# Feed-forward: who makes the low part of w_back, VectorE or GpSimd

### Which function is being tuned?

```python
logits = x_flat @ w_router.T
probs = softmax(logits); top_idx = argmax(probs); top_weight = probs[top_idx]
h = einsum('nd,ehd->enh', x_flat, w_fc)              # 2 experts, 512 -> 2048
a = square(where(h >= 0, h, 0.5 * h))
expert_out = einsum('enh,edh->end', a, w_proj)       # 2048 -> 512
out = einsum('end,en->nd', expert_out, mask * top_weight)
x = x + tanh(g_ffn[0]) * out
```

### What was edited?

GpSimd makes the low part of w_back in the feed-forward too. Its loop now goes by turns: `b_lo(t)`, and then one half (512 elements) of a front, two fronts ahead. VectorE no longer has `back_low(t)` in its turn. The mixture of experts later keeps VectorE for its backs.

```diff
@@ VectorE, the loop over FFN_M turns
                 if t in KEY_AT:
                     normalise_key(KEY_AT.index(t))
-                back_low(t)
                 dve.wait_ge(s_ah, t + 1)
                 dve.tensor_tensor(a_lo[t % 2], hidden_cols(t), a_hi[t % 2].bitcast(F32), ALU.subtract).then_inc(s_al, 1)
@@ GpSimd
-            for i in range(FC_AT + 1, Q_AT + 2):
-                front_half(i, 0)
-                front_half(i, 1)
+            for second in range(2):
+                front_half(FC_AT + 1, second)
+            for t in range(FFN_M):
+                pool.wait_ge(s_bh, t + 1)
+                pool.tensor_tensor(b_lo[:, t % 2, :], b_raw[t % 4], b_hi[:, t % 2, :].bitcast(F32), ALU.subtract).then_inc(s_blo, 1)
+                if t >= 1:
+                    front_half(FC_AT + 2 + (t - 1) // 2, (t - 1) % 2)
+            front_half(Q_AT + 1, 1)
             pool.wait_ge(s_xn, 2 * TOK)
```

### Where does the old version spend its time?

How to read it: one execution, slowest core, us unless ns; L and a number is a source line. 1 busy time by engine, 2 the same in 40 slices (tenths; PEclk the granted TensorE clock), 3 DMA queues, 4 the chain that set the end, 5 groups by cost and what they waited for, 6 DMA issues and landing times.

```text
span 579.6 us, 8794 instructions; the slowest of 8 cores (573.4 to 579.6 us)
## 1 busy us (share of the span) xinstructions
PE 539.6 (93%) x3012; PEld 429.3 (74%) x3012; DVE 416.5 (72%) x664; ACT 345.8 (60%) x660; POOL 365.8 (63%) x256
## 2 busy tenths in 40 slices
PE   6888989988888999978999998989999999999997
PEld 3355634333587999866788887778999999999996
DVE  1777998978479878976888788855565555655564
ACT  2887666677456656545758686644545545455451
POOL 0669999898045464544586868507676776767761
PEclk8989999989999999999899999999999999999999
DMA  8273334431264777552224312124544654554540
GB/s 235 72 165 89 102 92 99 91 118 48 80 191 182 249 252 249 189 182 74 74 79 140 130 54 109 38 74 146 189 186 171 209 191 151 212 183 170 194 146 36
DMA packets 26444, 81.72 MB, mean 141 GB/s; under 512 B 3121, under 2 KB 5313, under 8 KB 26274
## 3 DMA queue, kind: packets, MB, share of 16 engines
q1 hardware_dynamic: 25808, 80.47, 42.7%
q10 hardware_dynamic: 594, 0.71, 0.5%
HBM read 80.01 MB, written 1.16 MB: 140 GB/s over the span
## 4 chain that ended last, share of the span: by engine, by line
PE 44%; DVE 6%; issue 3%; ACT 2%; POOL 1%; DVEq 0%; ACTq 0%
PE bank L273 42%; PE bank L710 1%; DVE p_lo L1402 1%; DVE arena L1369 1%; DVE nb L1358 1%; DVE k_parts L1329 0%; ACT f_hi L831 0%; DVE bn L1119 0%; PE bank L688 0%; POOL f_lo L1476 0%; ACT p_hi L1067 0%; DVE rr L1365 0%; ACT xn_hi L859 0%; ACT bank L1035 0%; DVE arena L1344 0%
## 5 line engine op out<-in xcount | busy, mean ns | idle before, releaser
L1476 POOL TENSOR_TENSOR f_lo<-f_raw,f_hi 128x512 fp32r<-128x512 f32 x124 | 183.7, 1501 | 124.6 <-ACT f_hi L831 124.6
L273 PE MATMUL bank<-xn_hi,f_hi 128*128 128x256 f32 x472 | 133.3, 283 | 1.8 <-POOL f_lo L1476 1.1
L273 PE MATMUL bank<-xn_hi,f_lo 128*128 128x256 f32 x472 | 133.3, 283 | 0.0
L273 PE MATMUL bank<-xn_lo,f_hi 128*128 128x256 f32 x472 | 132.5, 283 | 0.0
L273 PE MATMUL bank<-b_hi,k_parts 128*128 128x512 f32 x304 | 107.3, 394 | 6.2 <-DVE k_parts L1276 5.6
L1115 DVE TENSOR_TENSOR b_lo<-arena,b_hi 128x512 fp32r<-128x512 f32 x76 | 81.7, 1075 | 41.4 <-ACT b_hi L837 41.3
L273 PEld LDWEIGHTS bank<-xn_hi,f_hi 128*128 128x128 f32 x472 | 90.3, 191 | 7.0 <-issue 1.7
L273 PEld LDWEIGHTS bank<-xn_lo,f_hi 128*128 128x128 f32 x472 | 89.9, 191 | 2.7
L273 PEld LDWEIGHTS bank<-xn_hi,f_lo 128*128 128x128 f32 x472 | 90.3, 191 | 0.0
L1228 DVE TENSOR_TENSOR_SCAN arena<-bank,arena 128x512 f32<-128x512 f32 x64 | 73.2, 1204 | 8.4 <-ACT bank L953 7.9
L831 ACT ACTIVATE f_hi<-f_raw 128x1024 fp32r<-128x1024 f32 x70 | 73.4, 1053 | 0.1
(11 more groups left out here) (213 smaller groups left out, 1039.7 us busy)
## 6 DMA issues: line engine op xcount, KB each, us to landing
arena<-w_back SPq DMA_DIRECT2D x46, 512.0 KB, 4.8
f_raw<-w_gu SPq DMA_DIRECT2D x44, 512.0 KB, 4.1
f_raw<-w_fc SPq DMA_DIRECT2D x16, 512.0 KB, 6.1
f_raw<-w_kv SPq DMA_DIRECT2D x8, 512.0 KB, 7.5
arena<-bc_dram SPq DMA_DIRECT2D x16, 256.0 KB, 4.7
arena<-rk_dram SPq DMA_DIRECT2D x8, 512.0 KB, 6.1
f_raw<-w_q SPq DMA_DIRECT2D x8, 512.0 KB, 4.8
arena<-bc_dram SPq DMA_DIRECT2D x16, 128.0 KB, 5.1
```

The source lines that it names most:

```text
L273: ins = pe.matmul(out, w, m, start=first and n == 0, stop=last and n == len(terms) - 1)
L1476: ins = pool.tensor_tensor(lo[:, n], f_raw[:, i % RAWS, n], hi[:, n].bitcast(F32), ALU.subtract)
```

### What were the times without the change?

| | |
|---|---|
| Median of 3 runs | 583.47 us (583.11 to 592.92) |
| Profiled execution | 581.48 us, span 579.6 us on the slowest core (6) |
| Busy over the span | TensorE 93%, VectorE 72%, ScalarE 60%, GpSimd 63% |
| Chain that ended last | TensorE 44%, VectorE 6%, issue 3%, ScalarE 2%, GpSimd 1% |
| GpSimd, w_fc and w_gu halves and the like (line 1476) | 124 instructions, 183.7 us, 1501 ns each |
| VectorE, b_lo (line 1115) | 76 instructions, 81.7 us, 1075 ns each |

### Did it help?

New time over old: 1.020, so slower.

The changed kernel takes 594.49 us (median of 4 runs, 593.53 to 595.90), the kernel before 583.29 us in the same set: ratio 1.020, 95% interval 1.0171 to 1.0230, so 11.2 us slower. The profiled execution took 593.53 us; its slowest core is core 4 (span 591.7 us).

What follows compares the result with a forecast made beforehand. The prediction took TensorE as the feed-forward's limit, made to wait in even turns by GpSimd's new order. A 13 us loss less 2 us of early idle time made 11 us slower: 594 us, range 585 to 602 us.

Steps and rivals of the forecast that it cites:

- TensorE is the limit of the stage, and VectorE's subtractions lie on no binding wait in most of it: Feed-forward: TensorE busy in every whole slice from 180 us on, so removing VectorE's 30.6 us wins at most early idle time.
- The chain is 0.9 us too long with 1.4 us for each GpSimd instruction: Even feed-forward turns: b_hi, then two GpSimd instructions, end about 203.9; hidden(t+2) starts 0.9 us late against 2.82 us queued.
- It comes 15 times: 13 us: Feed-forward: the late start of hidden(t+2) comes once in two turns, about 15 times, costing 13 us.
- The early idle time goes, 2 us back: Early feed-forward, near 170 us: TensorE's idle time shrinks without VectorE's w_back subtractions, counted as a 2 us gain.
- the 2.9 us on core 6: TensorE's idle time in the ten-us slice near 170 us, the most that removing VectorE's subtractions could win.
- The whole sum: Whole kernel: 13 us lost in even turns minus 2 us of early idle time won, 11 us slower.
- GpSimd has room in the odd turns: Odd feed-forward turns have slack: GpSimd's 5.6 us in two turns fit into the 6.5 us these then last.
- The way to the other side: Feed-forward: 1.2 us per GpSimd instruction, chain at most 0.5 us late, mostly hidden, early stalls vanish: 582 us; no separate chance.

### Why was the prediction right in the whole and off in its terms?

**The main cause.** The kernel became 11.2 us slower (583.29 to 594.49) because in every even turn TensorE's next product, hidden(t+2), came to wait for project(t-2) through three engines: ScalarE's rounding of b_hi(t), GpSimd's b_lo(t), and GpSimd's half of the w_fc front standing behind it. TensorE has two products of about 2.8 us together queued meanwhile (hidden(t+1) and project(t-1)); the chain is longer, and a two-turn period grew from 5.64 to 6.48 us. Shown: with the half put ahead of b_lo in even turns and all the same instructions, the kernel took 583.28 us, 0.9985 of the kernel before; with the same swap in odd turns it took 594.08 us.

**TensorE is the limit of the stage, and VectorE's subtractions lie on no binding wait in most of it.** Right. With them on GpSimd and the half put first in even turns, VectorE is rid of some 30 us and the time is that of the kernel before, ratio 0.9956 to 1.0014. But TensorE was not busy in every slice from 180 us to the end: between 240 and 252 us of the kernel before it waited three times for VectorE, 2.08 us together (core 4). The sum left this out.

**The chain is 0.9 us too long with 1.4 us for each GpSimd instruction.** Right in mechanism and nearly in size: a regular period grew by 0.84 us. The two instructions took 2.53 us together in the loop shown (201.97 to 204.50) instead of 2.8, but two gaps between engines, of 0.08 and 0.05 us, came on top. The trace shows only 0.57 us of the 0.84 as TensorE's idle time. The rest lies around the wait. Matmuls of 512 columns that follow each other start some 0.23 us apart, but the last one ahead of the wait counts as busy for 0.39 us, which hides 0.16 us; and the first one after it lasts 0.39 us where its like lasts 0.28, which is 0.11 us more. So the time lost per turn pair is read from period to period, not from the wait column.

**It comes 15 times: 13 us.** Somewhat too much: 14 fronts hang on the even turns, and TensorE waited 14 times. The last twelve are the regular ones, one in every two turns. From the first of them to the last, the starts of the same two hidden products are, on core 4 before and then after:

```profile
179.91 0.28 PE L273 MATMUL bank<-xn_hi,f_hi 128*128 128x256 f32 x1
...
242.40 0.28 PE L273 MATMUL bank<-xn_hi,f_hi 128*128 128x256 f32 x1
```

```profile
185.12 0.39 PE L273 MATMUL bank<-xn_hi,f_hi 128*128 128x256 f32 x1 [0.57 <-POOL f_lo L1475]
...
257.58 0.39 PE L273 MATMUL bank<-xn_hi,f_hi 128*128 128x256 f32 x1 [0.57 <-POOL f_lo L1475]
```

These 11 periods took 62.49 us before and 72.46 us after: 10.0 us more, on a mean of the eight cores 9.8 us.

**The early idle time goes, 2 us back.** This step failed. From hidden(0) to the first regular wait the stage did not become shorter but longer: by 5.3 us on core 4, on a mean of the eight cores by 3.9 us (2.6 to 5.3). What the prediction read as VectorE's did go: before, TensorE waited on core 4 for activation parts that VectorE made only behind the keys and b_lo, and after the change no such wait is left.

```profile
174.49 1.79 DVE L1255 SCALAR_TENSOR_TENSOR keys<-keys,gqk,arena 128x512 f32<-128x512 f32 x1
176.20 1.77 DVE L1115 TENSOR_TENSOR b_lo<-arena,b_hi 128x512 fp32r<-128x512 f32 x1
...
178.45 0.47 PE L273 MATMUL bank<-b_hi,k_parts 128*128 128x512 f32 x1 [1.35 <-DVE k_parts L1276]
```

Of the 2.9 us on core 6, which the prediction counted, only 1.51 us were of this kind; the other 1.42 us stood behind a load of w_back, for which ScalarE's b_hi waited 4.00 us there.

What the prediction left out is that the new order holds up the fronts at the start of the stage too. GpSimd had made the two halves for hidden(4) in one go; now they stand behind b_lo(1) and b_lo(2) (core 4 after):

```profile
163.66 1.29 POOL L1538 TENSOR_TENSOR b_lo<-arena,b_hi 128x512 fp32r<-128x512 f32 x1 [2.73 <-ACT b_hi L837]
164.92 1.74 POOL L1475 TENSOR_TENSOR f_lo<-f_raw,f_hi 128x512 fp32r<-128x512 f32 x1
166.62 1.27 POOL L1538 TENSOR_TENSOR b_lo<-arena,b_hi 128x512 fp32r<-128x512 f32 x1
167.85 1.25 POOL L1475 TENSOR_TENSOR f_lo<-f_raw,f_hi 128x512 fp32r<-128x512 f32 x1
...
169.16 0.39 PE L273 MATMUL bank<-xn_hi,f_hi 128*128 128x256 f32 x1 [2.50 <-POOL f_lo L1475]
```

No load is waited for in these rows. This first wait was 2.48 to 2.52 us on all eight cores, and hidden(4) came some 2.25 us later than before. The second wait took 2.05 us on core 4, up to 177.11, and 0.32 to 1.08 us on the others. On core 4 a late load of w_back stood behind it:

```profile
173.84 0.63 ACT L837 ACTIVATE b_hi<-arena 128x512 fp32r<-128x512 f32 x1 [2.57 <-DMA arena<-w_back]
```

The granted clock came on top. On core 4 it fell to 0.50 (1.2 GHz) from 178 to 181 us, just after the second wait; on the other seven cores it did so for some 3 us after the first wait. Before, it was 1.00 on all cores from 160 to 190 us, and so it was with the half put first in even turns. The stretch on core 4 after, busy us of TensorE, its weight loads, VectorE, ScalarE and GpSimd, then the clock:

```profile
178.00:181.00 3.00, 3.00 (x12) 2.71 (x12) 0.92 (x2) 0.38 (x1) 1.98 (x2) 0.50 0.33 71
```

A hidden and a project product here took 4.45 us where they take 2.82. From 160 to 190 us TensorE was busy 24.8 us on core 4, against 28.1 before.

**The whole sum.** On a mean of the eight cores the start cost 3.9 us and the regular waits 9.8 us; the end of the stage gave back 1.3 us (two waits for VectorE, 1.91 us on core 4, are gone there, and one of 0.78 us for GpSimd's b_lo is new). That is 12.3 us by the traces of one execution each, and 11.2 us in the medians. The forecast was 13 - 2 = 11. So the chain of the even turns was foreseen, but that the sum came so close was luck: the regular waits cost some 3 us less than forecast, and the start cost 3.9 us where 2 us were to come back. The start's loss hangs on the same order: with the half put first in even turns that stretch takes 26.3 us on a mean of the eight cores, as before (26.2), where the changed kernel takes 30.0.

**GpSimd has room in the odd turns.** Right: in the loop shown it still waits 1.00 us and 0.29 us for b_hi in a period of 6.48 us. With the half put first in even turns it does two halves and two b_lo in 5.64 us, and that is about all that it can do.

**The way to the other side: 1.2 us an instruction, lateness hidden by queued work, and early stalls that vanish.** The first came nearly true: 1.27 us an instruction in the loop shown, 1.36 us on a mean of the stage. But none of the lateness was hidden, and the early stalls grew.

### What carries over to other kernels?

An engine that runs two streams in one order ties them together: whatever stands behind an instruction inherits its wait, here the wait for a buffer that TensorE itself must free. Before moving work to an engine with idle time, follow the longest loop through the new order (release, rounding, each queued instruction, start of the consumer) and compare it with the work queued on the limiting engine; idle share says nothing of that. Do it for the first turns by themselves too: here they cost 3.9 of 12.3 us and were forecast as a gain. Where two orders do the same work, put first the one whose consumer comes first.

### What did the runs show of the hardware?

GpSimd and VectorE hindered each other here when both read two operands from SBUF. In the changed kernel GpSimd's subtraction of 512 elements took 1.29 us beside VectorE's PSUM work. With the subtraction of b_lo left on VectorE and only the wait for b_hi put into GpSimd's order, GpSimd's half took 1.82 us when VectorE's subtraction of 0.69 us began 0.05 us ahead of it. VectorE's multiplication of the keys took between 0.73 and 1.74 us in the changed kernel, on a mean 1.26 us where it was 1.06 (core 4). The Trainium skill (SBUF — State Buffer, "Who interferes with whom") says that a DVE instruction with two SBUF inputs contends with a GpSimd instruction that reads SBUF, and that the port pair they share is an exclusive lock. The 0.53 us by which the half lengthened, out of the 0.64 us that VectorE's instruction still had to run, agrees.

GpSimd's recorded lengths were slightly too long to add up: in the changed kernel b_lo at 201.97 has 1.29 us and the half behind it starts 1.24 us later. The Trainium skill (Perfetto Trace Analysis, "GPSIMD Engine Instruction") advises to take the spacing of starts instead of the reported length; here the two differ by 4%, which changes none of the readings above.
